# Second layer's projections: norm sums and their spreading in quarters of TensorE's array, squares and copies from PSUM on ScalarE

**Profile.** One profiled execution on the slowest core, in us unless ns is written; L12 is line 12 of the kernel. 1 busy time (PEld: TensorE's weight loads), 2 busy tenths in 40 slices (PEclk: granted clock), 3 DMA queues, 4 the chain that ended last, 5 costly groups with the idle time before them and its releaser, 6 DMA issues. The chain is left out here.

```text
span 3032.9 us, 55107 instructions
## 1 busy us (share of the span) xinstructions
PE 2215.7 (73%) x15932; PEld 1169.4 (39%) x15932; DVE 2021.6 (67%) x7931; ACT 1687.0 (56%) x3681; POOL 896.9 (30%) x3431
## 2 busy tenths in 40 slices
PE   2699969766777776776576996795677677677765
PEld 1233331243444444444342333322344444444453
DVE  4367624379888987879325774243978888888881
ACT  2167722226777877877222775212367877777751
POOL 2000000005666654545020000000166665544430
PEclk7789968856788888887687998696567888888878
DMA  2300010122333333431222001111223334434302
GB/s 73 91 1 1 0 53 5 71 64 80 90 94 110 113 112 102 119 103 41 85 75 63 1 0 30 28 56 42 67 80 87 110 107 114 117 107 115 93 5 102
DMA packets 182202, 212.91 MB, mean 70 GB/s; under 512 B 75497, under 2 KB 155513, under 8 KB 181113
## 3 DMA queue, kind: packets, MB, share of 16 engines
q1 hardware_dynamic: 181912, 209.56, 24.6%
HBM read 112.40 MB, written 96.99 MB: 69 GB/s over the span
## 5 line engine op out<-in xcount | busy, mean ns | idle before, releaser
L1486 PE MATMUL pc<-mix,ex 128*128 128x128 f32 (+2 forms) x2560 | 509.1, 342 | 441.8 <-ACT aT L1597 225.3
L1486 PEld LDWEIGHTS pc<-mix,ex 128*128 128x128 f32 (+2 forms) x2560 | 376.9, 218 | 681.9 <-DVE mix L1762 249.6
L1466 PE MATMUL pb<-dots,kron_pre 128*128 128x116 f32 (+40 forms) x784 | 380.4, 606 | 57.3 <-DMA dots<-dots_dram 56.5
L614 ACT ACTIVATE pt<-st 128x512 f32<-128x512 f32 x512 | 296.7, 602 | 174.9 <-PE st L542 168.6
L636 DVE TENSOR_REDUCE mx<-sm 128x1 f32<-128x1024 f32 x256 | 306.9, 1219 | 121.8 <-PE sm L527 111.6
L1560 ACT ACTIVATE junk<-xs,bound 128x212 bf16<-128x212 f32 (+44 forms) x416 | 336.7, 809 | 26.3 <-POOL bound L1361 25.7
L1597 ACT COPY aT<-pc 68x128 f32<-68x128 f32 (+4 forms) x704 | 233.0, 337 | 148.0 <-PE pc L1486 145.7
L1722 DVE MAX8 seg<-wk 128x8 f32<-128x26 f32 (+61 forms) x1664 | 243.3, 222 | 0.0
L1572 ACT ACTIVATE below<-xs,bound 128x212 bf16<-128x212 f32 (+25 forms) x208 | 168.4, 810 | 123.0 <-POOL bound L1361 96.1
L1542 ACT COPY dstage<-pa 128x72 f32<-128x72 f32 (+24 forms) x200 | 144.5, 725 | 162.7 <-PE pa L1447 160.6
L1685 DVE TENSOR_SCALAR_CACHE_REDUCE wk<-xs,bound 128x212 f32<-128x212 f32 (+25 forms) x208 | 170.2, 856 | 94.6 <-POOL bound L1361 94.2
(11 more groups left out here) (284 smaller groups left out, 3635.2 us busy)
## 6 DMA issues: line engine op xcount, KB each, us to landing
qT_dram<-qT SPq DMA_DIRECT2D x2, 4096.0 KB
qg<-qT_dram SPq DMA_DIRECT2D x64, 128.0 KB, 6.0
at_dram<-ostage SPq DMA_DIRECT2D x32, 256.0 KB, 6.5
mixed_out<-at_dram SPq DMA_DIRECT2D x16, 512.0 KB, 10.0
qsp<-qk_parts SPq DMA_DIRECT2D x6, 768.0 KB
ksp<-qk_parts SPq DMA_DIRECT2D x6, 768.0 KB
dots_dram<-dstage SPq DMA_DIRECT2D x16, 249.0 KB
dots_dram<-dstage SPq DMA_DIRECT2D x16, 241.0 KB
```

Source lines behind the costliest of these rows:

```text
L614: nc.scalar.activation(pt[:, kt, :], st[:, kt % 2, :], ACT.Exp).then_inc(st_free, 1)
L1466: mm = nc.tensor.matmul(pb[:, n % 2, 0:c1 - c0], kron_pre[:].rearrange("p h i -> p (h i)"), dots[:, t % 3, c0:c1], start=True, stop=not end)
L1486: mm = nc.tensor.matmul(pc[0:rows, b, m * P:(m + 1) * P], ex[:, p % 2, j, first_of[kb]:first_of[kb] + rows], mix[:, j, :], start=True, sto ...
```

**Timings so far.**

| what | us |
| --- | --- |
| measured time, median of 3 (lowest, highest) | 3021.35 (3017.48, 3045.21) |
| profiled execution, its span | 3034.58, 3032.9 |
| TensorE, VectorE, ScalarE busy in the whole span | 2215.7, 2021.6, 1687.0 |
| stage, batch 1: first projection to last VectorE operation | 453.94 to 588.46 |
| stage, batch 2: the same | 1940.76 to 2073.82 |
| reciprocal of a 16x512 tile of norms on VectorE, mean | 3.34 |
| store of the scaled queries, issue to the end of its transfers | 539.28 to about 550 |

**Reference program.**

```
q = (x @ Wq).reshape(b, n, H, DH).transpose(0, 2, 1, 3)   # x: (2, 1024, 128), H = 16, DH = 64
k = (x @ Wk).reshape(b, n, H, DH).transpose(0, 2, 1, 3)
v = (x @ Wv).reshape(b, n, H, DH).transpose(0, 2, 1, 3)
...                                                        # 4 memory keys and values are put in front
q = q / clip(norm(q, axis=-1), 1e-12)
k = k / clip(norm(k, axis=-1), 1e-12)
dots = einsum('bhid,bhjd->bhij', q, k) * 10.0              # then head mixing, top-64, softmax, gating
```

**Patch.** A group of four units is now called a half. The squares of four pairs stand in four of eight buffers; four matmuls with a 128x32 matrix write the norm sums of the four pairs to four strips of 32 partitions of one PSUM tile, two halves adding up in the same strips. The root and the reciprocal work on 128x512. Four matmuls of 32 rows each, one for each strip, spread the factors of a half into four PSUM banks at once. ScalarE squares and copies straight from PSUM (VectorE copied before). The spreading follows three halves behind. The values use the projections' two PSUM banks, and their matmuls follow the last copy of a projection, six in each of three turns.

```diff
--- before.py
+++ after.py
@@ -946,34 +946,34 @@
 
             with ExitStack() as ctx:
                 w3 = [sb(f"w3_{m}", [P, HW], ctx=ctx) for m in "qkv"]
-                sq = sb("sq", [P, 2, 512], ctx=ctx)
-                nr = sb("nr", [H, 2, 512], ctx=ctx)
+                sq = sb("sq", [P, PAIRS, 512], ctx=ctx)
+                nr = sb("nr", [P, 2, 512], ctx=ctx)
                 mk = sb("mk", [P, PAIRS, MEM], ctx=ctx)
                 mks = sb("mks", [P, PAIRS * MEM], ctx=ctx)
                 mkr = sb("mkr", [P, PAIRS * MEM], ctx=ctx)
-                pick = sb("pick", [P, PAIRS, H], ctx=ctx)
-                spread = sb("spread", [H, PAIRS, P], ctx=ctx)
+                pick = sb("pick", [P, 2, 32], ctx=ctx)
+                spread = sb("spread", [P, 2, P], ctx=ctx)
                 pq = ps("pq", [P, 2, 512], ctx)
                 pn = ps("pn", [P, 2, 512], ctx)
-                pb_ = ps("pspread", [P, 2, 512], ctx)
-                pv = ps("pv", [P, 2, 512], ctx)
+                pb_ = ps("pspread", [P, 4, 512], ctx)
...
                 UNITS = [(w, c, r) for w in range(2) for c in range(N // 512) for r in range(PAIRS)]
                 U = len(UNITS)
-                LAG = PAIRS + 2
+                HALVES = U // 4
+                LATE = 3
                 QK_SCALE = 10.0
                 VS = 2 * VB
-
-                def values_at(u):
-
-                    return range(2 * (u - U), min(2 * (u - U) + 2, VS)) if u >= U else range(0)
-
                 CG = 512 // GR
+
+                def values_at(h):
+
+                    per = -(-VS // LATE)
+                    return range(per * (h - HALVES), min(per * (h - HALVES + 1), VS)) if h >= HALVES else range(0)
 
                 def shaped(u, flat):
 
@@ -1007,53 +1007,70 @@
                     def _(pool):
                         nc.gpsimd.memset(pick[:], 0.0).then_inc(picks_set, 1)
                         pool.wait_ge(picks_set, 1)
-                        flat = pick[:].rearrange("p r h -> p (r h)")
-                        for half in range(2):
-                            nc.gpsimd.memset(flat[half * DH1:(half + 1) * DH1, half:PAIRS * H:H + 2], 1.0
-                                             ).then_inc(picks_set, 1)
-                            pool.wait_ge(picks_set, 2 + half)
-                        nc.gpsimd.tensor_copy(spread[:].rearrange("h r (two d) -> h (r two) d", d=DH1),
-                                              ident[0:H, 0:H].unsqueeze(2).to_broadcast([H, H, DH1])
-                                              ).then_inc(picks_set, 1)
+                        for at in range(2):
+                            for half in range(2):
+                                nc.gpsimd.memset(pick[half * DH1:(half + 1) * DH1, at, 2 * at + half:2 * at + half + 1], 1.0
+                                                 ).then_inc(picks_set, 1)
+                                pool.wait_ge(picks_set, 2 + 2 * at + half)
+                        for at in range(2):
+                            nc.gpsimd.tensor_copy(spread[:, at, :].rearrange("p (two d) -> p two d", d=DH1),
+                                                  d32[:, 2 * at:2 * at + 2].unsqueeze(2).to_broadcast([P, 2, DH1])
+                                                  ).then_inc(ones_in, 1)
 
                     @block.tensor
                     def _(pe):
-                        for u in range(U + LAG):
-                            if u < U:
-                                w, c, r = UNITS[u]
-                                if u % (U // 2) == 0:
-                                    pe.wait_ge((in_q, in_k)[w], 16)
-                                if u >= 2:
-                                    pe.wait_ge(copied, u - 1)
-                                nc.tensor.matmul(pq[:, u % 2, :], w3[w][:, r * P:(r + 1) * P],
-                                                 xnT[:, MEM + c * 512:MEM + (c + 1) * 512], start=True, stop=True
-                                                 ).then_inc(q_ready, 1)
-                            for k in values_at(u):
+                        def norms(h):
+
+                            g, at = divmod(h, 2)
+                            if h == 0:
+                                pe.wait_ge(picks_set, 5)
+                            if at == 0 and g >= 2:
+                                pe.wait_ge(root_ready, g - 1)
+                            pe.wait_ge(sq_ready, 4 * h + 4)
+                            for cg in range(4):
+                                mm = nc.tensor.matmul(pn[32 * cg:32 * cg + 32, g % 2, :], pick[:, at, :],
+                                                      sq[:, (4 * h + cg) % PAIRS, :], start=(at == 0), stop=(at == 1))
+                            mm.then_inc(sums_done, 1)
+
+                        def widen(h):
+
+                            g, at = divmod(h, 2)
+                            if h == 0:
+                                pe.wait_ge(ones_in, 2)
+                            pe.wait_ge(inv_ready, g + 1)
+                            if h >= 1:
+                                pe.wait_ge(scaled, 4 * h)
+                            for cg in range(4):
+                                mm = nc.tensor.matmul(pb_[:, cg, :], spread[32 * cg:32 * cg + 32, at, :],
+                                                      nr[32 * cg:32 * cg + 32, g % 2, :], start=True, stop=True)
+                            mm.then_inc(spread_done, 1)
+
+                        for h in range(HALVES + LATE):
+                            for m in range(4):
+                                u = 4 * h + m
+                                if u < U:
+                                    w, c, r = UNITS[u]
+                                    if u % (U // 2) == 0:
+                                        pe.wait_ge((in_q, in_k)[w], 16)
+                                    if u >= 2:
+                                        pe.wait_ge(copied, u - 1)
+                                    nc.tensor.matmul(pq[:, u % 2, :], w3[w][:, r * P:(r + 1) * P],
+                                                     xnT[:, MEM + c * 512:MEM + (c + 1) * 512], start=True, stop=True
+                                                     ).then_inc(q_ready, 1)
+                                if m == 1 and 1 <= h <= HALVES:
+                                    norms(h - 1)
+                                if m == 3 and h >= LATE:
+                                    widen(h - LATE)
+                            for k in values_at(h):
                                 b, c = k // 2, k % 2
                                 if k == 0:
                                     pe.wait_ge(in_v, 16)
+                                    pe.wait_ge(copied, U)
                                 if k >= 2:
                                     pe.wait_ge(v_done, k - 1)
-                                nc.tensor.matmul(pv[0:rows_of[b], k % 2, :], xnT[:, first_of[b]:first_of[b] + rows_of[b]],
+                                nc.tensor.matmul(pq[0:rows_of[b], k % 2, :], xnT[:, first_of[b]:first_of[b] + rows_of[b]],
                                                  w3[2][:, c * 512:(c + 1) * 512], start=True, stop=True
                                                  ).then_inc(v_ready, 1)
-                            if 1 <= u <= U:
-                                g, r = divmod(u - 1, PAIRS)
-                                if u == 1:
-                                    pe.wait_ge(picks_set, 4)
-                                if r == 0 and g >= 2:
-                                    pe.wait_ge(root_ready, g - 1)
-                                pe.wait_ge(sq_ready, u)
-                                nc.tensor.matmul(pn[0:H, g % 2, :], pick[:, r, :], sq[:, (u - 1) % 2, :],
-                                                 start=(r == 0), stop=(r == PAIRS - 1)).then_inc(sums_done, 1)
-                            if u >= LAG:
-                                g, r = divmod(u - LAG, PAIRS)
-                                if r == 0:
-                                    pe.wait_ge(inv_ready, g + 1)
-                                if u - LAG >= 2:
-                                    pe.wait_ge(scaled, u - LAG - 1)
-                                nc.tensor.matmul(pb_[:, (u - LAG) % 2, :], spread[:, r, :], nr[:, g % 2, :],
-                                                 start=True, stop=True).then_inc(spread_done, 1)
 
                         pe.wait_ge(msq, 1)
                         nc.tensor.matmul(pn[:, 0, 0:PAIRS * MEM], headones[:], mks[:], start=True, stop=True
@@ -1061,27 +1078,36 @@
 
                     @block.scalar
                     def _(act):
-                        for u in range(U + LAG):
-                            if u < U:
-                                act.wait_ge(copied, u + 1)
-                                if u >= 2:
-                                    act.wait_ge(sums_done, u - 1)
```

(81 more changed lines are left out.)

**Effect.** The edit saved 4.3% of the run time.

The changed kernel took 2900.21 us (median; 2884.48 to 2911.25) against 3033.28 us before in the same comparison: ratio 0.957, 95% interval 0.953 to 0.961. The profiled execution took 2911.25 us with a span of 2909.3 us, 123.6 us less than before. The stage runs from 450.77 to 522.23 us in batch 1 and from 1880.85 to 1952.31 us in batch 2: twice 71.5 us, where it was 134.5 and 133.1. These two differences (63.0 and 61.6) come to 124.6, the whole of the 123.6 within 1 us. Elsewhere the changed kernel took 3.2 us less ahead of the first stage, 6.3 more between the two and 2.1 less behind the second, which nearly cancels, so the gain lies in the stage.

The account below looks back on a forecast made before the run. TensorE was taken to bound the stage: eight halves 54 us, start 5 and tail some 26 make about 85 against 134.5 and 133.1. Two batches save about 98 us, giving 2924 us, 8 times in 10 between 2900 and 2962.

Parts of the forecast that it names:

- TensorE bounds the stage: In the stage, TensorE sets the pace: a unit's three products take 3.07 us back to back, four units 12.3.
- Strips run together: Small products side by side in strips of 32: four norm sums about 1.0 us, four spreads about 1.1.
- The rival: A group's four products run one after another, a half stays at 12.3 us, time about 3015; no separate chance given.
- A projection at 1.05 us: In each half on TensorE, four projections at 1.05 us each, part of 6.3 us for the half.
- ScalarE close behind: In each half, ScalarE needs 5.2 us with short gaps, tied to TensorE by two PSUM buffers; 6.7 us allowed.
- Sums and spreads in each of eight halves: Each half was priced with four sums, about 1.0 us, and four spreads, about 1.1, on TensorE.
- eight halves and the start: First part of the stage: eight halves in 54 us instead of about 104, plus 5 us start at low clock.
- The tail of about 26 us: Stage's end: 18 value matmuls at 0.99 us, three spreads, the last norm sum and memory keys, some 26 us.
- the store of the queries: Some 10 us long, issued well before the stage's end, so it hides.
- The sum: Whole stage about 85 us against 134.5 and 133.1; two batches save about 98 us.

**Why the prediction was right, and which terms were off.**

The main cause is what was predicted: the small products of four pairs of heads run side by side in strips of the array. Everything kept as in the changed kernel but each product put on the whole array with zeros around it, the stage takes 104.5 us instead of 71.5, and the time is 2966 us instead of 2900 (ratios to the kernel before of 0.981 and 0.957). That is over half of the 63 us which a stage lost, and the granted clock is 1.00 in both but for the first 5 us of a stage, so it has no part in this. The rest is in the table, from the profiled executions:

| kernel | stage, batch 1 and 2, us | time, ratio to before |
| --- | --- | --- |
| before | 134.5, 133.1 | 1 |
| before, ScalarE squares and copies from PSUM | 126.3, 120.3 | 0.994 |
| the same, small matrices padded to 128x128 | 106.2, 106.4 | 0.981 |
| the new order in groups of four, 128x128 matrices | 104.5, 104.3 | 0.981 |
| the change without ScalarE's copies (VectorE copies) | 103.9, 103.9 | 0.982 |
| the change | 71.5, 71.5 | 0.957 |

Point by point:

- **TensorE bounds the stage: right.** Before, a unit's three products stood back to back in 3.07 us; in the changed kernel a half of four units still has no wait of TensorE in it, and takes 5.89 us.
- **Strips run together, read from the score stage of the kernel before (16 instructions on 64x32 tiles in 1.07 us): right.** Four norm sums take 1.00 us and four spreads 1.07, where four of either on the whole array take 3.43 us: 3.4 and 3.2 times as fast. The Trainium skill, "TensorE: Matmul & The Clock Gate", section "Measured speedup vs the span model", gives 3.07 times for four row tiles of 32 at 512 columns; this trace agrees, with 3.2 times for such tiles. The rival, that the sums exclude each other because they stream through the same 128 rows, fell with the 1.00 us.
- **A projection at 1.05 us: too much.** That price was read in the old order, where each projection followed a product of another shape. A run of products with one shape goes at 0.86 us each. In the changed kernel two projections stand together, one of them costs 0.86 us and the pair 1.91, so four projections, a set of sums and a set of spreads come to 3.82 + 1.00 + 1.07 = 5.89 us, not 6.3.
- **ScalarE close behind, hence 6.7 us for a half: not needed.** A square and a copy hold ScalarE for about a microsecond a unit, since the two overlap by 0.1 us in its timeline (square at 476.63, copy at 477.12); TensorE never waited for it in the steady halves. Only in the first three halves, which have no spreads yet, was ScalarE the slower one: TensorE waited 0.18 to 1.13 us at a time for its copies, 1.8 us in all.
- **Sums and spreads in each of eight halves: counted twice.** The prediction put four sums and four spreads into each of the eight halves, and three sets of spreads and the last set of sums into the tail as well: eleven and nine sets, where the kernel has eight of each. By its own prices that is 4.3 us too much. With the two terms before, eight halves and the start came to 59 us in the prediction; they took 47.3 (450.77 to 498.09).
- **The tail of about 26 us: nearly right,** at 24.1 us, and the store of the queries, issued at 496.22 us, did hide.
- **The sum.** A stage of 85 us was forecast and 71.5 measured, so two batches saved 124.6 us in the profiled executions instead of 98. The direction and the mechanism stood, the size was off, all to one side: per stage 4.3 us for the sets counted twice, 3.2 for ScalarE, 3.0 for the projections, 1.9 for the tail. The median of 2900.21 us lies 0.2 us inside the range of 2900 to 2962, and that was luck.

Behind the price of a projection lies a cost which the prediction did not name. In the kernel before, the pitch from projection to norm sum is 1.06 us, from norm sum to spread 0.96 and from spread to projection 1.05, with matrices of 128x128, 128x16 and 16x128. Padded to 128x128, in the kernel before with ScalarE's copies, the same products in the same order go at 0.86 us each. A stage falls from 126.3 and 120.3 us to 106.2 and 106.4; about 5 us of the step in batch 1 are a stretch at half the clock that the unpadded kernel had in that batch alone. The 16x128 shape by itself costs nothing extra: where two 16x128 products follow each other, the pair takes 1.91 us, 0.86 for one and 1.05 for the one with a change behind it. The Trainium skill, "TensorEngine Tiling (Array Packing)", section "Key Properties", says that a change of tiling mode drains TensorE; these runs agree that a change costs time, 0.10 to 0.20 us, and do not show whether a drain is the reason. The changed kernel has four changes of shape for four units instead of twelve, and saves there as well: of the 6.4 us that four units lost (12.28 to 5.89), about 5.2 are six products of 0.86 us fewer one after the other and about 1.2 the eight changes fewer, an estimate from these pitches.

ScalarE's part is small alone (8 and 13 us of a stage) and larger with the strips. With the strips and VectorE copying, TensorE waited three times 6.2 to 6.4 us for scalings that stood behind a 3.35 us reciprocal on VectorE, with two shorter waits 22.5 us in a stage, and about half of the stage's gain was gone (103.9 us for a stage, 2973 us in all). VectorE's operations fill only 14.7 of the 22.7 us of two halves there, so its load alone is not the limit; the order is, as far as this one order shows. How much another order on VectorE would get back stays open.

**What to carry to other kernels.**

Price a matmul from a row where its neighbours have its own shape, and add each change of shape as a cost of its own: for single small products, padding the matrix with zeros to the full 128x128 was faster than a narrow one between full ones (2.58 us instead of 3.07 for three products). If four small products can wait for each other, strips of the array do them in about the time of one (1.00 and 1.07 us here). Add up the sets of work over the whole stage once, so that none is priced twice. Once TensorE has half the work, look at which engine's queue puts a long operation ahead of what TensorE needs next, and move the short, urgent ones to another engine.

**What the runs showed of the hardware.**

A narrow matrix is not cheaper than a padded one: 128x16 and 16x128 products cost 0.96 and 1.05 us in a mixed sequence, zero-padded ones 0.86, and so did one of two 16x128 products in a row. Four column strips that stream four different tiles through the same 128 rows took 1.00 us together, as good as four row strips (1.07).

The clock did not follow waits in one simple way. In batch 1 of the kernel before with ScalarE's copies alone, after a wait of 1.89 us for the first reciprocal, the granted clock was 0.50 (1.2 GHz) from 475 to 480 us, while in that kernel with its small matrices padded it stayed at 1.00 (2.4 GHz) from 480 to 490 us around a wait of 2.23 us. In windows of the two kernels, in that order:

```profile
475.00:480.00 5.00, 5.00 (x7) 1.13 (x6) 0.69 (x1) 0.25 (x2) 0.00 (x0) 0.50 0.00 0
```

```profile
480.00:490.00 10.00, 7.64 (x18) 2.98 (x17) 4.47 (x3) 5.35 (x10) 0.00 (x0) 1.00 0.00 0
```

The matrices need not be what makes the difference. In batch 2 of the first kernel the same wait stands at the same place, and the clock stayed at 1.00 from 1915.5 us to the end of the value matmuls; the spread behind the wait took 1.12 us, where it took 1.56 in batch 1:

```profile
1936.17 1.12 PE L1055 MATMUL pspread<-nr,spread 16*128 16x512 f32 x2 [1.89 <-DVE nr L1106]
```

What does make the difference stays open.
